# Layer 0 attention: where half of a head pair's value projection is issued

**Trace summary.** One profiled execution on the slowest core, in us unless ns is written; L12 is line 12 of the kernel. 1 busy time (PEld: TensorE's weight loads), 2 busy tenths in 40 slices (PEclk: granted clock), 3 DMA queues, 4 the chain that ended last, 5 costly groups with the idle time before them and its releaser, 6 DMA issues. The chain is left out here.

```text
span 3164.7 us, 48457 instructions
## 1 busy us (share of the span) xinstructions
PE 2957.2 (93%) x18056; PEld 2391.5 (76%) x18056; DVE 2222.5 (70%) x3787; ACT 1811.5 (57%) x2902; POOL 1270.3 (40%) x868
## 2 busy tenths in 40 slices
PE   5999999999999999999969968999999976999998
PEld 4888888788887888888859964555555445999998
DVE  5777777777777777777654546777777735588886
ACT  3554555555555555555535525888888853366664
POOL 2111111111111111111123435888887753568885
PEclk9999999999999999999989987999999988999999
DMA  8101010010100101000025635434443123278887
GB/s 264 39 11 34 11 37 11 18 33 12 37 11 17 31 14 37 11 17 18 4 74 203 212 117 165 117 116 121 121 121 101 48 81 107 101 197 232 235 237 184
DMA packets 203996, 281.32 MB, mean 89 GB/s; under 512 B 18195, under 2 KB 141234, under 8 KB 203664
## 3 DMA queue, kind: packets, MB, share of 16 engines
q1 hardware_dynamic: 184576, 247.05, 24.7%
q0 software_dynamic: 18656, 30.82, 5.2%
q10 hardware_dynamic: 544, 0.52, 0.0%
HBM read 196.08 MB, written 85.87 MB: 89 GB/s over the span
## 5 line engine op out<-in xcount | busy, mean ns | idle before, releaser
L309 POOL TENSOR_TENSOR a_w_stage<-a_w_stage,a_consts 128x256 f32<-128x256 f32 x64 | 39.5, 617 | 1232.1 <-PE a_scores L36 1197.0
L1673 POOL TENSOR_TENSOR c_pT_lo<-c_prob,c_pT_hi 128x1024 fp32r<-128x1024 f32 x192 | 456.2, 2383 | 113.9 <-ACT c_pT_hi L1756 109.6
L395 ACT ACTIVATE a_prob<-a_scores,a_neg_max 128x1024 f32<-128x1024 f32 x256 | 286.3, 1118 | 362.3 <-DVE a_neg_max L493 362.1
L493 DVE TENSOR_REDUCE a_neg_max<-a_scores 128x1 f32<-128x1024 f32 x256 | 310.5, 1213 | 109.9 <-PE a_scores L36 109.9
L388 ACT ACTIVATE a_pT_hi<-a_probT 128x512 fp32r<-128x512 f32 x512 | 279.1, 598 | 188.9 <-PE a_probT L732 188.8
L1868 DVE TENSOR_REDUCE c_neg_max<-c_max 128x2 f32<-128x1024 f32 x248 | 302.3, 1219 | 68.9 <-PE c_max L2101 67.8
L440 DVE TENSOR_TENSOR a_pT_lo<-a_probT,a_pT_hi 128x512 fp32r<-128x512 f32 x512 | 327.9, 683 | 21.0 <-ACT a_pT_hi L388 21.0
L1750 ACT ACTIVATE c_prob<-c_scores 128x1024 f32<-128x1024 f32 x256 | 261.3, 1021 | 70.6 <-PE c_scores L2112 66.0
L732 PE MATMUL a_probT<-k_ident,a_prob 128*128 128x128 f32 x2048 | 268.5, 273 | 17.5 <-DVE a_pT_lo L440 17.5
L732 PEld LDWEIGHTS a_probT<-k_ident,a_prob 128*128 128x128 f32 x2048 | 232.9, 140 | 43.2 <-issue 22.6
L34 PE MATMUL m_h<-m_rT_hi,m_w_hi 128*128 128x256 f32 x880 | 253.6, 288 | 1.9 <-DVE m_rT_lo L2608 1.9
(11 more groups left out here) (339 smaller groups left out, 8531.9 us busy)
## 6 DMA issues: line engine op xcount, KB each, us to landing
m_w_in<-L_ffn_w_in SPq DMA_DIRECT2D x117, 512.0 KB, 5.4
e_w_in<-L_ffn_w_in SPq DMA_DIRECT2D x32, 1024.0 KB, 7.0
qk_dram<-c_stage SPq DMA_DIRECT2D x64, 256.0 KB, 3.5
c_q_rows<-qk_dram SPq DMA_DIRECT2D x32, 512.0 KB, 4.9
c_k_rows<-qk_dram SPq DMA_DIRECT2D x32, 512.0 KB, 5.6
rows_in_dram<-a_blank SPq DMA_DIRECT2D x1, 10062.0 KB, 38.9
m_row_in<-rows_in_dram SPq DMA_DIRECT2D x39, 258.0 KB, 6.6
a_w_stage<-L_xattn_Wq_in SPq DMA_DIRECT2D x64, 128.0 KB, 2.3
```

Source lines behind the costliest of these rows:

```text
L395: a(prob[:, qt, :], ps_s[:, qt % 2, :], ACT.Exp, bias=neg_max[:, qt:qt + 1], accum_out=row_sum[:, par, qt:qt + 1]).then_inc(exp_done, 1)
L493: ve.tensor_reduce(neg_max[:, qt:qt + 1], ps_s[:, qt % 2, :], AX.X, ALU.max, negate=True).then_inc(max_done, 1)
L1673: g.tensor_tensor(flat(pT[1][:, kt - 1]), flat(prob[:, kt]), flat(pT[0][:, kt - 1]).bitcast(F32), ALU.subtract).then_inc(lo_pool, 1)
```

**Old kernel.**

| what | value |
|---|---|
| median of three runs | 3173.49 us (3169.22 to 3175.47) |
| span of the profiled execution | 3164.7 us |
| TensorE busy over the span | 2957.2 us (93%) |
| VectorE, ScalarE, GpSimd busy over the span | 2222.5, 1811.5, 1270.3 us |
| stretch from 60 to 1600 us (layer 0 attention) | 1540 us |
| TensorE, VectorE, ScalarE busy in that stretch | 1503.06, 1118.31, 793.60 us |
| granted TensorE clock in that stretch | 1.00 |

**Reference program.**

```python
def _L0_xattn_ref(x, latents, ...):          # x: context (8, 512, 256), latents: the stream (8, 512, 256)
    xn, ln = _layernorm(x, ...), _layernorm(latents, ...)
    q = ln @ Wq + bq                          # 256 -> 8 heads x 128
    k, v = jnp.split(jnp.concatenate([xn, ln], axis=1) @ Wkv + bkv, 2, axis=-1)   # 1024 keys
    sim = jnp.einsum('bhid,bhjd->bhij', q * DH ** -0.5, k)
    out = jnp.einsum('bhij,bhjd->bhid', jax.nn.softmax(sim, axis=-1), v)
    return out.transpose(0, 2, 1, 3).reshape(b, -1, INNER) @ Wo + bo
```

**Patch.** The uses `v2` and `v3` leave the first step of the pairs 0, 1 and 2 of every batch and are issued in the second step, between `turn3` and `qk0`. The fourth pair of a batch keeps its order. The `plan` list is read by all engines, so the ScalarE and VectorE reads of these banks move along. `fin1`, the first reader of what `v2` and `v3` produce, comes later in the same second step.

```diff
             if par == 0:
-                steps = "scores0 turn3 qk0 qk1 scores1 fin0 scores2 fin1 turn0 scores3 qk2 v0 turn1 v1 v2 out0 turn2 v3 out1"
+                steps = "scores0 turn3 qk0 qk1 scores1 fin0 scores2 fin1 turn0 scores3 qk2 v0 turn1 v1 out0 turn2 out1"
+                if hp == 3:
+                    steps = "scores0 turn3 qk0 qk1 scores1 fin0 scores2 fin1 turn0 scores3 qk2 v0 turn1 v1 v2 out0 turn2 v3 out1"
             elif hp == 1 and b:
-                steps = "scores0 turn3 qk0 zt0 scores1 fin0 scores2 fin1 zt1 turn0 scores3 lg0 qk1 turn1 qk2 out0 turn2 out1"
+                steps = "scores0 turn3 v2 v3 qk0 zt0 scores1 fin0 scores2 fin1 zt1 turn0 scores3 lg0 qk1 turn1 qk2 out0 turn2 out1"
             elif hp == 2 and b:
-                steps = "scores0 turn3 qk0 scores1 fin0 scores2 fin1 cn0 turn0 scores3 qk1 turn1 qk2 out0 turn2 out1"
+                steps = "scores0 turn3 v2 v3 qk0 scores1 fin0 scores2 fin1 cn0 turn0 scores3 qk1 turn1 qk2 out0 turn2 out1"
             elif hp < 3:
-                steps = "scores0 turn3 qk0 scores1 fin0 scores2 fin1 turn0 scores3 qk1 turn1 qk2 out0 turn2 out1"
+                steps = "scores0 turn3 v2 v3 qk0 scores1 fin0 scores2 fin1 turn0 scores3 qk1 turn1 qk2 out0 turn2 out1"
```

**Forecast.** TensorE was taken to bound the stage, busy 1503 of its 1540 us. About 11 us of new waits less 10 us of removed ones gave about +1 us, so 3174 us, range 3163 to 3186 us.

**Outcome.** The kernel now needs 0.56% more time.

| kernel | median us | runs | against the kernel before |
|---|---|---|---|
| before | 3172.79 (3169.22 to 3175.47) | 4 | 1 |
| changed | 3187.44 (3184.62 to 3189.81) | 4 | 1.0056, interval 1.0044 to 1.0067 |

The changed kernel is slower by 14.7 us by the medians, and by 17.8 us by the ratio 1.0056, which is not the quotient of the two medians. Instructions, bytes and granted clock are unchanged (48457 instructions, mean clock 0.975 in both), and TensorE's busy time nearly so (2957.2 and 2959.3 us). So TensorE waits more.

The account below looks back on a forecast made before the run.

Parts of the forecast that it names:

- That TensorE bounds the stage and that only its gaps can move: Whole stage: TensorE busy 1503 of 1540 us at full granted clock, no matmul added or removed, so only its gaps change.
- `qk0` starts some 0.4 to 0.5 us late: Second step, `qk0` after `v2` and `v3`: TensorE waits for `v2`'s bank, adding 10 to 12 us in 24 steps.
- 13.7 x 24/32, about 10 us, as gone: First step, `v2` and `out0`: waits for value-tile banks, 13.7 us over 32 pairs, vanish in the 24 changed pairs.
- more evenness of VectorE's load may give back about a microsecond: Between the two steps: two VectorE reads of 0.69 us leave the first step, perhaps returning about a microsecond.
- The rival named in the prediction: Second steps: ScalarE mostly ahead, no new wait, old waits vanish, about 3163 us; chance of faster by over 0.2% 0.28.

**Why the time rose, and where the prediction went wrong.**

The forecast was 3174 us, no change to speak of; measured was 3187.44 us, slower by 0.56%, outside the range of 3163 to 3186 us.

**The main cause.** In the second step of 24 pairs the query projection `qk0` has become the third use of two PSUM banks after the transposes `turn3`, and TensorE waits until ScalarE and then VectorE have read the bank of the value tile `v2`: 1.0 us in 23 of the steps and 0.45 us in the first. That is 23 us over the stage; some 5 us came back in the first steps, and the stage, the attention of layer 0, grew by 18.5 us (1588.7 to 1607.3 us). With the scores of the second query tile (`scores1`) ahead of `qk0` in 17 of the 24 steps, an order which VectorE's row maximum follows too, the stage became 17 us shorter than in the changed kernel, 1.05 us for each step but the first. ScalarE still came to `v2` 2.5 us after TensorE had left `turn3`, as late as in the changed kernel; only TensorE had work in that time. With that order in all 24 the kernel took 3172.4 us, although it made a new wait of 1.5 us in 6 of the steps.

**That TensorE bounds the stage and that only its gaps can move: right.** Its busy time was 2957.2 and 2959.3 us, the clock the same, and its wait at one kind of place explains the difference.

**The step "`qk0` starts some 0.4 to 0.5 us late": right in its place, too small by half.** This step failed by the most: the new waits came to 23 us where 10 to 12 were forecast. It took ScalarE's arrival at the next bank from the kernel before, 1.9 us after TensorE had left `turn3`, and kept it. In the changed kernel it is 2.5 us (714.66 against 712.18 us), since the change had also taken the value tile `v3` from between the transposes `turn2` and the output tile `out1` in the first step. Those 1.5 us of TensorE work had given VectorE time to finish its reads. Without them VectorE's row maximum of the scores `scores0`, which the exponential needs, began 0.15 us after TensorE had left `turn3`, where it had been 0.53 us before, and the exponential waited 0.45 us for it. The wait at `qk0` became 1.0 us. Where `v3` was left in its place and only `v2` moved, the maximum began 0.54 us before TensorE had left `turn3` and ScalarE reached `v2` after 1.9 us, as in the kernel before; the transposes `zt0`, again a third use of two banks, waited 0.4 us, close to the size that was forecast. The very first step of the changed kernel says the same: no output tiles stand ahead of it for VectorE to read, and its wait is 0.45 us. The prediction took the timing of the engines that follow from a trace in which `v3` still gave them time, and the change moves `v3`.

That the forecast came even this close was partly luck. The rows that the prediction names put the end of `v3` at 707.51 + 1.52 + 1.45, about 710.5 us, and the free bank at 709.42 + 0.60 + 0.69, about 710.7 us: 0.2 us late and not 0.4 to 0.5. What it left out made up for that: after VectorE's read TensorE took some 0.15 us to start (in the kernel with both readers' orders changed the read ended at 710.32 us and `qk0` started at 710.47).

The wait has two parts, ScalarE's order and VectorE's lateness, and they do not simply add up. With ScalarE reading `v2` ahead of the exponential the wait fell by 0.66 us (3173.4 us), with VectorE taking the maximum ahead of the last output tile by 0.56 us (3177.2 us), with both by 0.59 us (3176.1 us): with both, VectorE works without a gap for 3.8 us and sets the end itself.

The Trainium skill says in "PSUM — Partial Sum Buffer", section "Engine vs sequencer instructions", that the queues of ScalarE, VectorE and GpSimd are strictly first in, first out; by that rule a full bank waits behind whatever stands ahead of it in the list. The trace of the changed kernel agrees: TensorE left `v2` at 713.69 us, and ScalarE began to read it at 714.66, the moment the exponential was through.

**The step "13.7 x 24/32, about 10 us, as gone": wrong.** It spread TensorE's waits for value tiles, 13.7 us in the kernel before, evenly over the 32 pairs. They were not even: about 10.2 us of them stood in the fourth pairs, which the change does not touch. There, in six of the eight batches, `out0` waited 1.14 us for `v1`'s bank, in this row of the kernel before,

```profile
802.19 0.36 PE L34 MATMUL a_pj<-a_wo_hi,a_oT_hi 128*128 128x256 f32 x1 [1.14 <-DVE a_v_lo L440]
```

and 1.15 us in the changed kernel, as this row of it shows:

```profile
811.40 0.36 PE L34 MATMUL a_pj<-a_wo_hi,a_oT_hi 128*128 128x256 f32 x1 [1.15 <-DVE a_v_lo L442]
```

The other 3.4 us or so stood in the second pairs of seven batches, 0.30 us at `v2` and 0.19 us at `out0` in each. Only the wait at `v2` went. The prediction said that the order left there keeps a free bank ahead of `out0`; in these pairs `out0` waited as before, first the row of the kernel before, then that of the changed one:

```profile
701.51 0.36 PE L34 MATMUL a_pj<-a_wo_hi,a_oT_hi 128*128 128x256 f32 x1 [0.19 <-DVE a_v_lo L440]
```

```profile
707.48 0.36 PE L34 MATMUL a_pj<-a_wo_hi,a_oT_hi 128*128 128x256 f32 x1 [0.18 <-DVE a_v_lo L442]
```

In the first and third pairs the profile names no wait for a value tile before or after, though in the kernel before the weight load of `out0` came 0.24 us late there, and in the changed kernel it no longer does. Timed by TensorE's starts, the first steps of all three kinds of pair lost 3.08 us each, of which two value uses explain 2.86: 0.22 us gained, or 5 us over 24 pairs, in place of 10.

**The step "more evenness of VectorE's load may give back about a microsecond": nothing of it is seen.** Its opposite is: with `v3` gone from the first step, VectorE came to the row maximum 0.68 us later against TensorE than before (0.15 us after `turn3` in place of 0.53 us ahead of it). VectorE's reads of `v2` and `v3` left a place where TensorE had work ahead of it, and came to one where it had none. That the spacing of the reads matters and not their sum is our reading of this.

**The rival named in the prediction,** that ScalarE is ahead of the sample in most steps and `v2` is read in time, is refuted: all 24 steps show the wait, 23 of them within 0.02 us of each other, and most of the old waits stayed.

**What to carry to other kernels.**

When work is moved between stages of a pipelined kernel, price the place that it leaves as carefully as the one that it enters: a filler on TensorE gives the engines that read its results time to catch up, and taking it away makes the next wait longer, here 1.0 us where it was about 0.4 with the filler in place. Count the uses of a rotating buffer between two points at which the readers are busy; with two banks the third one waited here, and with something between the second and the third that needs no bank (`scores1`, 1.4 us) it did not. Then look at the next use: where one more use (`zt0`) stood beside, the same order made `fin0` wait 1.5 us in six steps. A total of waits is to be spread over the places where they occur before a share of it is counted as a gain.

The Trainium skill, "Perfetto Trace Analysis", section "Matmuls", asks that independent groups rotate through different PSUM banks, so that one's evacuation overlaps the next one's matmuls. The traces agree as long as the reader keeps pace: `v2` and `v3` in a row waited for nothing, and `qk0`, the third use of the two banks, waited 1.0 us.

**What the runs showed of the hardware.**

- The schedule repeats closely: the same step took 25.64 to 25.68 us in seven batches of the changed kernel, and a wait was the same within hundredths. Differences of 0.2 us per step can be read from one trace each, where whole times of one execution differ by some 5 us in a part that no edit touched (1533.7 to 1539.5 us behind the stage). What makes that part vary stays open.
- A wait costs TensorE more than its idle time in the profile: at `qk0` 0.83 us idle stood for 1.0 us of lost start distance, and 0.17 us for 0.33. The difference of 0.16 us is the tail of the last matmul before the wait, whose row has 0.28 us where it adds 0.12 to the distance between starts. The first matmul after the wait also took longer (0.47 us in place of 0.39), and the next one started 0.08 us later than usual; so did the first one after transposes, with no wait at all (0.48 us at 707.51 in the kernel before).
